# Selective-scan state in place in two PSUM banks, C rows by DMA broadcast, B broadcast at the core

### Which function is being tuned?

```python
x_dbl = jnp.einsum('btd,ed->bte', xc, W_xproj)
dt_in = x_dbl[..., :DT_RANK]
Bm = x_dbl[..., DT_RANK:DT_RANK + D_STATE]          # 16 rows
Cm = x_dbl[..., DT_RANK + D_STATE:]                 # 16 rows
dt = jax.nn.softplus(jnp.einsum('btr,dr->btd', dt_in, W_dt) + b_dt)
dA = jnp.exp(jnp.einsum('btd,ds->btds', dt, A))
dBu = jnp.einsum('btd,bts->btds', dt * xc, Bm)
def step(h, inp):
    dA_t, dBu_t, C_t = inp
    h = dA_t * h + dBu_t
    y = jnp.einsum('bds,bs->bd', h, C_t)
    return (h, y)
...
y = y + xc * D_skip
y = y * jax.nn.silu(z)
out = jnp.einsum('btd,cd->btc', y, W_out)
out = out * jax.lax.rsqrt(jnp.mean(out * out, axis=-1, keepdims=True) + 1e-06) * ln_w
return out + res
```

### What was edited?

The state is kept in two PSUM banks, one for even and one for odd steps: TensorE broadcasts B into the bank, VectorE multiplies it by dt*x in place and scans it in place. The product with C then reads the bank and writes the SBUF tile that GpSimd adds up. The C rows (and B rows with them, copied by ScalarE into `rest`) are stored to DRAM once for a chunk and read back by DMA, two steps at a time, copied to 128 partitions, into a ring of four slots. On VectorE the product of the step before moves in front of the B multiply. On TensorE `spread` broadcasts only B, moves into the early list right behind `core`, and waits for the product of the step before (`g_done`). The copy of the residual is kept in DRAM instead of in `xm`; ScalarE's job `keep` goes. The ring of hidden tiles has 12 slots instead of 16. The transfers of an image's input and output become jobs of the same list on the DMA-issuing engine SP, in one queue with the row transfers. GpSimd's `rms2` scales in place and adds the residual that has come back.

```diff
 FACTOR_LEAD = 0.00510582561
 PARTS = 3
 PROWS = PARTS * WH * E
-HBANKS, HSLOTS, NST = 2, 16, 4
+HBANKS, HSLOTS, NST = 2, 12, 4
+GS, CSLOTS, CPARTS = 2, 4, 1
 WT_TILES = [(0, 5), (5, 5), (10, 4)]
 ROUTE_STEPS = 5
 
...
         put(p + 8, st, "pre_split", k)
         put(p + 9, st, "pre_mid", k)
...
         for f in range(len(FACTORS)):
             put(p + 8 + f, st, "pre_log", k, f)
         put(p + 12, st, "pre_dt", k)
@@ -98,6 +100,14 @@
         for s in range(S // 2):
             put(p + 14 + s // 4, st, "decay", k, s)
             put(S * k + 3 + s // 4, "M", "decay", k, S // 2 + s)
+
+    for g in range(TICKS_N // GS):
+        tick = GS * (g - 1)
+        put(tick % TICKS_N, "M" if g else "F", "rows_in", g)
+    put(0, "F", "load_x")
+    put(0, "B", "residual_in")
+    put(10, "M", "residual_out")
+    put(TICKS_N - 1, "B", "store")
 
     def norm(tag, stage, *ticks_):
         for n, tick in enumerate(ticks_):
...
     norm("b", "B", 15, 17, 19, 21, 23)
     put(24, "B", "ln_add")
...
         early[t].append(("M", "core", *step))
-        late[t].append(("M", "spread", *step))
+        early[t].append(("M", "spread", *step))
     put(TICKS_N - 1, "M", "core_tail")
     return [a + b for a, b in zip(early, late)]
...
         bc = sb("bc", [128, 2, WIDE], BF16)
 
 
-        pB, pC = pb("pB"), pb("pC")
+        rows_b = sb("rows_b", [128, CSLOTS, GS * CPARTS * WIDE])
+        rows_d = nc.dram_tensor("rows_d", (NCH, S * CPARTS * WIDE), F32, kind="Internal").ap()
+        residual_d = nc.dram_tensor("residual_d", (TILE, JJ * WH * C), F32, kind="Internal").ap()
+
+        pB = [pb(f"pB{n}") for n in range(2)]
         pH = [pb(f"pH{n}") for n in range(HBANKS)]
         pW, pY = pb("pW"), pb("pY")
         pM = [pb(f"pM{n}") for n in range(2)]
...
+            def residual_in(body, a):
+
+                sp.wait_ge(*nth("stored", a - 1, 16 * JP * WH))
+                sp.dma_start(flat(x3), residual_d).then_inc(sems["residual_back"], 16)
+
...
                 if "B" in body.stages:
-                    a = body.image["B"]
-                    sp.wait_ge(*nth("y_added_b", a, NG))
-                    for n in range(JP * WH):
-                        jp, wh = divmod(n, WH)
-                        sp.dma_start(tokens(out, a, jp, wh),
-                                     x3[jp * H:jp * H + H, :, wh, :]).then_inc(sems[f"stored{n}"], 16)
-
-            iterations(sp, part)
-            for n in range(JP * WH):
-                sp.wait_ge(*nth(f"stored{n}", IMAGES - 1, 16))
+                    sp.wait_ge(*nth("residual_added", a - 1))
+                else:
+                    sp.wait_ge(*nth("residual_ready", a))
+                sp.dma_start(residual_d, flat(x12)).then_inc(sems["kept"], 16)
+
+            def rows_out(body, a, k):
+
+                n = cols(k)[-1]
+                sp.wait_ge(*nth("rows_copied", a, k + 1))
+                dst = rows_d[k, 0:S * CPARTS * n].rearrange("(s p n) -> p s n", p=CPARTS, n=n)
+                for p in range(CPARTS):
+                    r = S * (2 - CPARTS + p)
+                    sp.dma_start(dst[p], rest[r:r + S, :n]).then_inc(sems["rows_stored"], 16)
+
+            def rows_in(body, a, g):
+
+                k, s = divmod(g * GS, S)
+                m = GS * CPARTS * cols(k)[-1]
+                if s == 0:
+                    sp.wait_ge(*nth("rows_stored", a, 16 * CPARTS * (k + 1)))
+                else:
+                    ahead = 1 if s + GS == S else 0
+                    sp.wait_ge(*nth("g_done", a, GS * (g + ahead - CSLOTS + 1)))
+                src = rows_d[k:k + 1, s // GS * m:(s // GS + 1) * m].broadcast_to([128, m])
+                sp.dma_start(rows_b[:, g % CSLOTS, 0:m], src).then_inc(sems[f"rows_loaded{g % CSLOTS}"], 16)
+
+            parts = dict(load_x=load_x, store=store, residual_in=residual_in, residual_out=residual_out,
+                         rows_out=rows_out, rows_in=rows_in)
+            iterations(sp, lambda body: run_jobs(body, parts))
+            sp.wait_ge(*nth("stored", IMAGES - 1, 16 * JP * WH))
 
 
         @block.gpsimd
...
                 pool.wait_ge(*nth("r_rstd", a))
-                for n in range(JP * WH):
-                    pool.wait_ge(*nth(f"stored{n}", a - 1, 16))
-                TT(rows(x3), rows(xh["b"]), each(stat["r"][:, 2, :]), ALU.mult).then_inc(sems["r_scaled"], 1)
+                TT(rows(xh["b"]), rows(xh["b"]), each(stat["r"][:, 2, :]), ALU.mult).then_inc(sems["r_scaled"], 1)
                 pool.wait_ge(*nth("r_scaled", a))
-                pool.wait_ge(*nth("kept", a))
-                TT(flat(x3), flat(x3), flat(xm), ALU.add).then_inc(sems["residual_added"], 1)
+                pool.wait_ge(*nth("residual_back", a, 16))
+                TT(flat(x3), flat(x3), flat(xh["b"]), ALU.add).then_inc(sems["residual_added"], 1)
 
             def ln_add(body, a):
 
...
-                act.wait_ge(*nth("C_ready", a, S * (k - 1)))
+                act.wait_ge(*nth("rows_stored", a, 16 * k))
+                go(rest[0:2 * S, :n], bank[0:2 * S, :n], ACT.Copy).then_inc(sems["rows_copied"], 1)
+                act.wait_ge(*nth("B_ready", a, S * (k - 1)))
                 go(bc[:, k % 2, :n], bank[:, :n], ACT.Copy).then_inc(sems["bc_hi"], 1)
                 bank = shared(body, "pre_projdt", k)
...
+                dve.wait_ge(*nth("rows_copied", a, k + 1))
                 dve.wait_ge(*nth("bc_hi", a, k + 1))
                 dve.wait_ge(*nth("bc_mid", a, k))
                 dve.tensor_tensor(rest[64:128, :n], pM[body.bank("pre_projbc", k)][64:128, :n], bc[64:128, k % 2, :n],
...
@@ -1053,30 +1096,30 @@
             def product(a, t):
 
                 k = t // S
-                n = cols(k)[-1]
-                dve.wait_ge(*nth("scan_done", a, t + 1))
-                dve.wait_ge(*nth("C_ready", a, t + 1))
-                dve.tensor_tensor(state[:, t % NST, :n], state[:, t % NST, :n], pC[:, :n],
-                                  ALU.mult).then_inc(sems["g_done"], 1)
-
-            def core(body, a, k, s):
-                n, t = cols(k)[-1], S * k + s
-                st = state[:, t % NST, :n]
-
-                old = t - NST
+                n, old = cols(k)[-1], t - NST
                 if old >= 0:
                     dve.wait_ge(*nth("acc_done", a, old // S * (S - 1) + max(old % S, 1)))
                 else:
                     dve.wait_ge(*nth("acc_done", a, old % S - (S - 1)))
+                dve.wait_ge(*nth("scan_done", a, t + 1))
+                dve.wait_ge(*nth(f"rows_loaded{t // GS % CSLOTS}", a, 16 * (t // (GS * CSLOTS) + 1)))
+                r = (CPARTS * (t % GS + 1) - 1) * n
+                dve.tensor_tensor(state[:, t % NST, :n], pB[t % 2][:, :n], rows_b[:, t // GS % CSLOTS, r:r + n],
+                                  ALU.mult).then_inc(sems["g_done"], 1)
+
+            def core(body, a, k, s):
+                n, t = cols(k)[-1], S * k + s
+                h = pB[t % 2][:, :n]
+
+                if t:
+                    product(a, t - 1)
                 if s == 0:
                     dve.wait_ge(*nth("dtx_done", a, k + 1))
                 dve.wait_ge(*nth("B_ready", a, t + 1))
-                dve.tensor_tensor(st, dtx[:, k % 2, :n], pB[:, :n], ALU.mult).then_inc(sems["dBu_done"], 1)
-                if t:
-                    product(a, t - 1)
+                dve.tensor_tensor(h, dtx[:, k % 2, :n], h, ALU.mult).then_inc(sems["dBu_done"], 1)
                 dve.wait_ge(*nth("decay_done", a, t + 1))
                 dve.wait_ge(*nth("dBu_done", a, t + 1))
-                dve.tensor_tensor_scan(out=st, data0=dA[:, s, :n], data1=st, initial=0.0, op0=ALU.mult,
+                dve.tensor_tensor_scan(out=h, data0=dA[:, s, :n], data1=h, initial=0.0, op0=ALU.mult,
                                        op1=ALU.add).then_inc(sems["scan_done"], 1)
 
             def core_tail(body, a):
...
-            def broadcast(a, t, bank, row, used, ready):
+            def broadcast(a, t):
 
                 k, s = divmod(t, S)
+                bank = pB[t % 2]
                 m = cols(k)[-1]
                 if s == 0:
                     pe.wait_ge(*nth("bc_done", a, k + 1))
-                pe.wait_ge(*nth(used, a, t))
-                mm(bank[:, :m], pickm[:, row + s:row + s + 1].broadcast_to([128, 128]), bc[:, k % 2, :m], start=True,
-                   stop=True).then_inc(sems[ready], 1)
+                pe.wait_ge(*nth("g_done", a, t - 1))
+                mm(bank[:, :m], pickm[:, s:s + 1].broadcast_to([128, 128]), bc[:, k % 2, :m], start=True,
+                   stop=True).then_inc(sems["B_ready"], 1)
 
             def core(body, a, k, s):
                 if S * k + s == 0:
-                    broadcast(a, 0, pB, 0, "dBu_done", "B_ready")
+                    broadcast(a, 0)
 
             def spread(body, a, k, s):
 
                 t = S * k + s
                 if t + 1 < TICKS_N:
-                    broadcast(a, t + 1, pB, 0, "dBu_done", "B_ready")
```

(56 more changed lines are left out.)

### Where does the old version spend its time?

How to read it: one execution, slowest core, us unless ns; L and a number is a source line. 1 busy time by engine, 2 the same in 40 slices (tenths; PEclk the granted TensorE clock), 3 DMA queues, 4 the chain that set the end, 5 groups by cost and what they waited for, 6 DMA issues and landing times.

```text
span 15867.2 us, 174657 instructions
## 1 busy us (share of the span) xinstructions
PE 10196.6 (64%) x37575; PEld 3906.5 (25%) x37575; DVE 13029.2 (82%) x20284; ACT 8220.3 (52%) x15156; POOL 8824.1 (56%) x5792
## 2 busy tenths in 40 slices
PE   5666666666666666666666666666666666666665
PEld 1222222222222222222222222222222222222222
DVE  4888888888888888888888888888888888888886
ACT  3555545555455555555554555545555555555453
POOL 2655555555565555555555655556555555555564
PEclk7777777777777777777777777777777777777776
DMA  0000000000000000000000000000000000000000
GB/s 10 1 1 5 5 5 5 5 1 5 5 5 5 1 5 5 5 5 2 4 5 5 5 5 1 5 5 5 5 1 5 5 5 5 1 5 5 5 3 5
DMA packets 216621, 66.61 MB, mean 4 GB/s; under 512 B 214160, under 2 KB 215360, under 8 KB 215360
## 3 DMA queue, kind: packets, MB, share of 16 engines
q1 hardware_dynamic: 215360, 52.98, 1.8%
HBM read 27.27 MB, written 25.69 MB: 3 GB/s over the span
## 4 chain that ended last, share of the span: by engine, by line
PE 36%; DVE 33%; issue 16%; ACT 5%; POOL 3%; DVEq 1%; ACTq 0%; POOLq 0%; SPq 0%; DMA 0%
DVE state L1079 8%; PE pH L1217 7%; PE pY L1249 7%; DVE state L1074 6%; DVE hid L1017 4%; PE pC L1293 3%; PE pB L1293 3%; PE pM L1284 3%; PE pY L1171 2%; ACT hid L724 2%; PE pW L1231 2%; DVE state L1059 2%; PE pM L1190 2%; POOL ysum L599 1%; DVE ysum L1089 1%
## 5 line engine op out<-in xcount | busy, mean ns | idle before, releaser
L599 POOL TENSOR_TENSOR ysum<-ysum,state 128x448 f32<-128x448 f32 (+1 forms) x3584 | 5363.1, 1496 | 4728.3 <-DVE state L1059 4698.4
L1079 DVE TENSOR_TENSOR_SCAN state<-dA,state 128x448 f32<-128x448 f32 (+1 forms) x4096 | 4707.6, 1149 | 3.4
L1074 DVE TENSOR_TENSOR state<-dtx,pB 128x448 f32<-128x448 f32 (+1 forms) x4096 | 2268.5, 554 | 1014.7 <-PE pB L1293 987.8
L1017 DVE TENSOR_TENSOR hid<-hid,pW 128x448 f32<-128x448 f32 (+1 forms) x3072 | 1693.7, 551 | 1393.2 <-PE pW L1231 759.7
L796 ACT ACTIVATE dA<-dt,A 128x440 f32<-128x440 f32 (+1 forms) x4096 | 2155.3, 604 | 1009.5 <-POOL dt L580 1007.3
L1293 PE MATMUL pB<-bc,pickm 128*128 128x448 bf16 (+1 forms) x4096 | 1662.6, 406 | 1509.7 <-DVE state L1074 1349.9
L1059 DVE TENSOR_TENSOR state<-state,pC 128x448 f32<-128x448 f32 (+1 forms) x4096 | 2270.3, 554 | 1.2
L724 ACT ACTIVATE hid<-pH,hbias_f 128x336 f32<-128x336 f32 (+1 forms) x2048 | 1089.1, 583 | 1453.4 <-PE pH L1217 1448.9
L1293 PE MATMUL pC<-bc,pickm 128*128 128x448 bf16 (+1 forms) x4096 | 1673.6, 409 | 144.4 <-DVE state L1059 100.6
L1231 PE MATMUL pW<-wT_f,pick 128*128 128x336 bf16 (+1 forms) x2048 | 780.8, 381 | 930.3 <-DVE hid L1017 871.1
L1217 PE MATMUL pH<-dual_f,win_f 64*128 64x448 f32 (+1 forms) x4096 | 1156.5, 647 | 210.0 <-ACT hid L724 208.9
(11 more groups left out here) (201 smaller groups left out, 16296.7 us busy)
## 6 DMA issues: line engine op xcount, KB each, us to landing
xin<-in_x_dram SPq DMA_DIRECT2D x128, 196.0 KB
out_dram<-x SPq DMA_DIRECT2D x128, 196.0 KB
win_f<-in_L_ffn_W_dram SPq DMA_DIRECT2D x2, 256.0 KB
win_b<-in_L_ffn_w_dram SPq DMA_DIRECT2D x2, 128.0 KB
wout_f<-in_L_ffn_W_dram SPq DMA_DIRECT2D x1, 256.0 KB
cw<-in_L_conv_kernel_dram SPq DMA_DIRECT2D x3, 48.0 KB
wout_b<-in_L_ffn_w_dram SPq DMA_DIRECT2D x2, 64.0 KB
ex<-in_L_ffn_b_dram SPq DMA_DIRECT2D x6, 2.0 KB
```

Of the source, the lines that this page charges most:

```text
L599: TT(ysum[:, k % 2, :n], before, state[:, t % NST, :n], ALU.add).then_inc(sems["acc_done"], 1)
L1017: dve.tensor_tensor(hid[:, slot, :n], hid[:, slot, :n], pW[:, :n], ALU.mult).then_inc(sems["weighed"], 1)
L1074: dve.tensor_tensor(st, dtx[:, k % 2, :n], pB[:, :n], ALU.mult).then_inc(sems["dBu_done"], 1)
L1079: dve.tensor_tensor_scan(out=st, data0=dA[:, s, :n], data1=st, initial=0.0, op0=ALU.mult, op1=ALU.add).then_inc(sems["scan_done"], 1)
```

### How long did it take before?

| | |
|---|---|
| time, median of 3 runs | 15,875.66 us (15,872.41 to 15,884.73) |
| profiled execution, its time / its span | 15,868.98 us / 15,867.2 us |
| TensorE matmul busy | 10,196.6 us, 64% |
| VectorE (DVE) busy | 13,029.2 us, 82% |
| ScalarE (ACT) busy | 8,220.3 us, 52% |
| GpSimd (POOL) busy | 8,824.1 us, 56% |
| granted TensorE clock, mean | 0.747 |
| chain that ended last, by engine | PE 36%, DVE 33%, issue 16%, ACT 5%, POOL 3% |
| DMA, mean over the span | 4 GB/s |

### What did the forecast say?

VectorE and TensorE were taken to bound the kernel in turns where the change acts. The terms -500 - 100 - 670 + 450 + 200 gave -620 us, so 15,250 us, range 14,700 to 15,850.

### What happened to the run time?

The edit cost 4.7% of the run time.

The changed kernel takes 16,610.92 us (median of 4 runs, 16,576.37 to 16,676.13) against 15,874.03 us before (15,865.29 to 15,884.73): a ratio of 1.0469, 95% interval 1.0435 to 1.0503. It is slower by 737 us. The profiled execution took 16,676.13 us; its span is 16,674.3 us, at a mean granted TensorE clock of 0.691 against 0.747 before.

The account below looks back on a forecast made before the run.

Parts of the forecast that it names:

- first term: VectorE's wait for B, 987.8 us: nearly gone with B ahead of the late jobs, half charged as returning elsewhere, -500 us.
- strongest way to slower: TensorE loses its one-step head start; late jobs delay mask products 0.2 us per step, 820 us: some 16,200 us; slower 0.17.
- tighter coupling: Closer dependence between engines, charged together with row loads queueing behind image stores: +200 us.
- C broadcasts: Broadcasts of C, 1673.6 us busy, leave TensorE; mostly inside the wait for B, so only -100 us more.
- scan term: VectorE's scan, state and B in PSUM, no longer stretches beside GpSimd: 4096 x 0.164 = -670 us, if VectorE sets the pace.
- price of the dependent pair: On VectorE the scan directly follows its multiply: 0.08 us plus a little, 4096 times, and PSUM writes, +450 us.

### Why was the prediction wrong?

I forecast 15,250 us, faster, with a range of 14,700 to 15,850; measured were 16,611 us, 4.7% slower than before. **The main cause is the new place of the B broadcast.** It stands in front of TensorE's late jobs and waits for the product of the step before, so it holds them all until VectorE has finished its own late jobs of the step before. TensorE's wait for that product rose from 1350 us (for the B multiply, before) to 4852 us, and VectorE in turn stood 1333 us longer for the expert masks that TensorE makes among those late jobs. With the broadcast put behind the late jobs again and nothing else changed, the kernel takes 15,544 us, 1067 us less; with that placement alone put into the kernel before, it takes 17,162 us, 1289 us more (about 1062 us of VectorE's waiting there is for the C broadcast, which the changed kernel no longer has).

**The step that failed is the first term**, the one on VectorE's wait for B: I took the wait of 988 us as nearly won and charged half of it for what would turn up at the next mask product, -500 us in all. The wait did go (988 to 154 us by the waits), but the mask wait and the wait before the convolution's input copy grew by 1360 + 279 = 1639 us of idle time, about twice the 838 us of idle time that was won in front of the B multiply. (The second of the two waits needs the other parts too: it is 10.3 us with the placement alone as well as with B behind the late jobs.) I had even written that late jobs would begin only after the product, and given the lost head start as the strongest way to slower, at 0.2 us a step and 16,200 us; the two waits grew by 1639 / 4096 = 0.40 us for each of the 4,096 scan steps. The mistake was to size the returning wait by the wait removed. It had to be sized by the head start: before, the wait stood *behind* the late jobs, and while VectorE made its own late jobs TensorE could do its share. One line of the diff moves the wait ahead of all of a step's late jobs on that engine; the idle time that it removes says nothing about that. The further 200 us charged for tighter coupling and for row loads queueing behind image stores did not make up for it.

**The C broadcasts**, 100 us hoped for: not isolated. With the broadcast behind the late jobs, VectorE's wait for B was 688 us against 988 before, in a kernel without C on TensorE. That is of the hoped-for direction, but other parts differ too.

**The scan term was right.** I expected 670 us from a scan that no longer stretches beside GpSimd. Busy time of the scans fell from 4707.6 to 4010.0 us, 698 us, and the mean to 979 ns against the 985 estimated for an undisturbed one. In the kernel before with only B's place changed, where the state still lies in SBUF, the scan stays at 1125 ns. The saving became time only where VectorE did not wait for something else instead, as with B behind the late jobs. The prediction put nothing for VectorE's other instructions; three groups of them became shorter by 320 us together, and why was not isolated. The Trainium skill, SBUF — State Buffer, section "Who interferes with whom", says that a VectorE instruction with two SBUF inputs contends with a GpSimd one that reads SBUF, and that one with at most one SBUF input, outside the modes that use both ports, does not. By that rule the scan should be free of it once one input is in PSUM, and the trace agrees: 979 ns in each of the three kernels with the state in PSUM.

**The price of the dependent pair was set too low**, at 450 us: 0.08 us a step plus a little. VectorE's idle time in front of scans and products rose by 492 us, to 422.5 us (0.103 us for each scan) and 74.1 us. But in the kernel before the product stood between the multiply and the scan and overlapped with its neighbours, and the scan began 0.08 us before the product's end. With the scan right behind its multiply that goes too: the overlap of VectorE's instructions fell from 1204.5 to 851.8 us, 353 us. If all of that belongs to the pair, as an estimate, the price is 845 us. This term and the 320 us of shorter other instructions, which had no term, missed in opposite directions.

**The row transfers were harmless.** Only the 16 C rows of a chunk are stored (28 KB; the B rows copied with them stay in SBUF). A 448 KB row load lands after 3.8 us; VectorE waited 1.4 us in all for rows and 32.8 us for image input, and the waits of GpSimd and ScalarE show none for rows or the residual. The load of an image's input has 2% of the chain that ended last, 0% before, but the same 2% stand in the kernel with B behind the late jobs, which is faster.

So the other parts together are a gain: with B behind the late jobs 15,544 us, a ratio of 0.9784 to the kernel before. On VectorE that gain is made up of 698 us of scan, 301 us of other instructions that became shorter and 269 us of idle time in front of the B multiply, less 338 us of lost overlap, 491 us of idle time in front of scans and products, 80 us in front of the mask multiply and 30 us elsewhere: 329 us, by which the span is shorter. The placement turned it into a loss.

### What carries over to other kernels?

On an in-order engine, price an instruction that is moved forward by what it waits for and not by how long it runs: everything behind it inherits that wait, and if the wait is for the partner engine's current step, the engine's head start is gone. Before moving a broadcast to where its consumer no longer waits, either leave it behind the work that needs no wait, which gave 15,544 us here, or free its buffer a step earlier. With the reader placed earlier, the product right behind its scan, the kernel took 16,091 us, 520 us less than the changed kernel and still more than the one before; a further bank was not run. A wait that disappears at one line is to be looked for in the same engine's total idle time: in the changed kernel, and with the placement alone, it came back larger at other lines. And an instruction that separates two dependent ones is worth its overlap as well as the gap that it hides.

### What did the runs show of the hardware?

A scan that runs in place in PSUM takes about as long as an undisturbed one in SBUF: the shortest of all 4,096 (336 columns) takes 0.861 us with the state in PSUM and 0.839 us in SBUF. What differs is the spread: the longest takes 1.096 us in PSUM and 5.178 us in SBUF.

GpSimd gained more than VectorE: its add fell from 1496 to 1016 ns, 1723 us over the 3,584 of that form, without a change to it. It runs beside VectorE's B multiply and scan. The scan now takes one input from SBUF instead of two; the B multiply took one before as well. In the kernel before with only B's place changed the add stays at 1496 ns.

The mean granted TensorE clock fell from 0.747 to 0.691 with the change and to 0.707 with B behind the late jobs, where TensorE has fewer matmuls than before (33,479 against 37,575) and is busy with them 58% and 61% of the span against 64%. One group of expert matmuls (pY, fp32, x4096) took a mean of 626 ns before and 706 to 711 ns in those two. TensorE: Matmul & The Clock Gate of the Trainium skill, section "What's actually happening", has the clock set by how busy the array has been; the direction of these numbers agrees with it. What the lower clock costs was not isolated.
